# Order of five places in a fused convolution and expert kernel: weight loads, a copy, a residual, a quad's sum, two accumulators

### Which function is being tuned?

```python
x = x + deformable_conv(ln_c(x))        # x: (8, 64, 16, 16), normalized over channels
t = to_tokens(x)                        # 256 tokens of 64 channels for each image
t = t + experts(ln_t(t))
# deformable_conv: a 3x3 convolution gives offsets (py, px) and attention logits for 8 groups x 9 taps
off  = conv2d(x, w_off, b_off);  attn = softmax(conv2d(x, w_attn, b_attn), over the 9 taps)
samp = bilinear_sample(x of the group, base_y + off_y, base_x + off_x)
out  = einsum('bgnkhw,bgkhw,ognk->bohw', samp, attn, w_out) + b_out
# experts: top 2 of 16
probs = softmax(x @ gate_w + gate_b);  top 2, renormalized -> dispatch (tokens x 16)
hidden = silu(x @ w1[e]) * (x @ w2[e])                  # 64 -> 128, for every expert e
out = sum over e of dispatch[:, e] * (hidden @ w3[e])   # 128 -> 64
```

### What was edited?

Five places. (1) w_pos is loaded second on the SyncE queue and w_xl third on ScalarE's queue, behind the small constants, which now go first; before, w_xl was second on SyncE's and w_pos third on ScalarE's. (2) ScalarE copies tile 1's column positions ("centres") one step earlier, ahead of the second part of tile 0's column weights. (3) Tile 0's residual and statistics stand ahead of pick 6; only its y stays behind. (4) Tile 0's last quad of experts is scaled by one VectorE operation and added by GpSimd, where four chained VectorE operations added it onto the base; GpSimd writes tile 0's result. With it the product hid of step 5 stands ahead of the rest of tile 1's routing. (5) Tile 1's last eight experts go through two accumulators in turn, the base is merged into one of them, and a last addition joins the two.

```diff
--- before.py
+++ after.py
@@ -48,7 +48,7 @@
 
 
 EXPERT_STEPS = tuple((0, QUAD * q, QUAD) for q in range(QUADS)) + ((1, 0, 4), (1, 4, 4), (1, 8, 4), (1, 12, 2), (1, 14, 2))
-WHOLE = {0: (0, 1, 2), 1: (4, 5, 6)}
+WHOLE = {0: (0, 1, 2, 3), 1: (4, 5)}
 
 WARM = (20, 5, 4, 4)
 WGT_BUFS = 4
@@ -184,7 +184,7 @@
         total = sb("total", [P, TILES, QUAD, C])
         pair_sum = sb("pair_sum", [P, TILES, 2, C])
         base = sb("base", [P, TILES, C])
-        partial = sb("partial", [P, TILES, QUAD - 1, C])
+        partial = sb("partial", [P, 2, C])
         result = sb("result", [P, TILES, C])
 
         banks = ctx.enter_context(nc.psum_tensor("banks", [P, 8, 512], F32))
@@ -265,6 +265,8 @@
         s_acc = sem("s_acc")
         s_total = sem("s_total")
         s_sum = sem("s_sum")
+        s_merge = sem("s_merge")
+        s_result = sem("s_result")
 
         block = ctx.enter_context(nc.Block())
 
@@ -307,7 +309,7 @@
         @block.sync
         def _(sp):
             sp.dma_start(x_tok[:], x_tokens).then_inc(s_x, 16)
-            sp.dma_start(wxl[:], w_xl).then_inc(s_wxl, 16)
+            sp.dma_start(wp[:], w_pos).then_inc(s_wp, 16)
             sp.wait_ge(s_wxl, 16)
             sp.dma_start(w12[0:C], w1).then_inc(s_w1, 16)
             sp.dma_start(w12[C:P], w2).then_inc(s_w2, 16)
@@ -316,7 +318,10 @@
             sp.dma_start(gw[:], gate).then_inc(s_gate_in, 16)
             sp.dma_start(gb[:], gate_bias).then_inc(s_gate_in, 16)
             for j in range(TILES):
-                sp.wait_ge(s_acc, expert_reads(len(EXPERT_STEPS) if j else WHOLE[1][0]))
+                if j == 0:
+                    sp.wait_ge(s_sum, 2)
+                else:
+                    sp.wait_ge(s_result, 1)
                 sp.dma_start(out[:, j, :], result[:, j, :]).then_inc(s_stored, 16)
             sp.wait_ge(s_stored, 16 * TILES)
 
@@ -399,22 +404,25 @@
 
                 j = EXPERT_STEPS[q][0]
                 pool.wait_ge(s_acc, expert_reads(q + 1))
-                if q == WHOLE[j][2]:
-                    pool.wait_ge(s_total, 3 * j + 2)
+                pool.wait_ge(s_total, {1: 0, 2: 2, 3: 3, 5: 5}[q])
                 nc.gpsimd.tensor_tensor(total[:, j], total[:, j], scaled[q % 2][:], ALU.add).then_inc(s_total, 1)
 
             def add_residual(j):
 
-                pool.wait_ge(s_total, 3 * j + 1)
                 pool.wait_ge(s_norm2[j], NORM2["x1"])
+                if j == 0:
+                    pool.wait_ge(s_total, 1)
+                else:
+                    pool.wait_ge(s_acc, expert_reads(WHOLE[1][0] + 1))
                 nc.gpsimd.tensor_tensor(total[:, j, 0], total[:, j, 0], x1[:, j], ALU.add).then_inc(s_total, 1)
 
             def sum_total(j):
 
-                pool.wait_ge(s_total, 3 * j + 3)
+                pool.wait_ge(s_total, (4, 6)[j])
                 nc.gpsimd.tensor_tensor(pair_sum[:, j], total[:, j, 0:2], total[:, j, 2:4], ALU.add).then_inc(s_sum, 1)
                 pool.wait_ge(s_sum, 2 * j + 1)
-                nc.gpsimd.tensor_tensor(base[:, j], pair_sum[:, j, 0], pair_sum[:, j, 1], ALU.add).then_inc(s_sum, 1)
+                nc.gpsimd.tensor_tensor(result[:, 0] if j == 0 else base[:, 1], pair_sum[:, j, 0], pair_sum[:, j, 1],
+                                        ALU.add).then_inc(s_sum, 1)
 
             token_deviation(0)
             gate_exp(0)
@@ -422,11 +430,11 @@
             add_scaled(1)
             add_residual(0)
             add_scaled(2)
+            gate_exp(1)
+            add_scaled(3)
             sum_total(0)
-            gate_exp(1)
+            add_residual(1)
             add_scaled(5)
-            add_residual(1)
-            add_scaled(6)
             sum_total(1)
 
         @block.vector
@@ -668,9 +676,10 @@
             pick(3)
             pick(4)
             pick(5)
+            for step in ("x1", "stats", "moments", "eps"):
+                residual_norm(0, step)
             pick(6)
-            for step in ("x1", "stats", "moments", "eps", "y"):
-                residual_norm(0, step)
+            residual_norm(0, "y")
             pick(7)
             pick(8)
             for step in route_steps[:ROUTE["gdif"]]:
@@ -690,31 +699,42 @@
                 j, first, n = EXPERT_STEPS[q]
                 dve.wait_ge(s_eo, q + 1)
                 dve.wait_ge(s_route[j], ROUTE["disp"])
+                if q == 3:
+                    dve.wait_ge(s_total, 1)
                 if q == 5:
-                    dve.wait_ge(s_total, 1)
-                if q == 6:
-                    dve.wait_ge(s_total, 3)
+                    dve.wait_ge(s_total, 4)
                 dst = total[:, j] if q == WHOLE[j][0] else scaled[q % 2][:]
                 nc.vector.tensor_tensor(
                     dst, banks[:, EO_BANK + q % 2, 0:QUAD * C].rearrange("p (i c) -> p i c", c=C),
                     disp[:, j, first:first + n].unsqueeze(2).broadcast_to([P, QUAD, C]), ALU.mult).then_inc(s_acc, 1)
 
-            def finish_experts(q):
+            def add_experts(q):
 
                 j, first, n = EXPERT_STEPS[q]
                 dve.wait_ge(s_eo, q + 1)
                 for i in range(n):
                     e = first + i
-                    k = e - (E - QUAD)
-                    if k == 0:
-                        dve.wait_ge(s_sum, 2 * j + 2)
-                        before = base[:, j]
-                    else:
-                        dve.wait_ge(s_acc, expert_reads(q) + i)
-                        before = partial[:, j, k - 1]
-                    after = result[:, j] if k == QUAD - 1 else partial[:, j, k]
-                    nc.vector.scalar_tensor_tensor(after, banks[:, EO_BANK + q % 2, C * i:C * (i + 1)],
-                                                   disp[:, j, e:e + 1], before, ALU.mult, ALU.add).then_inc(s_acc, 1)
+                    src = banks[:, EO_BANK + q % 2, C * i:C * (i + 1)]
+                    if q == 6 and i < 2:
+                        nc.vector.tensor_scalar(partial[:, i], src, disp[:, j, e:e + 1], None,
+                                                ALU.mult).then_inc(s_acc, 1)
+                        continue
+                    dve.wait_ge(s_acc, expert_reads(q) + i - 1)
+                    if q == 7 and i == 0:
+                        dve.wait_ge(s_merge, 1)
+                    nc.vector.scalar_tensor_tensor(partial[:, i % 2], src, disp[:, j, e:e + 1], partial[:, i % 2],
+                                                   ALU.mult, ALU.add).then_inc(s_acc, 1)
+
+            def merge_base():
+
+                dve.wait_ge(s_sum, 4)
+                dve.wait_ge(s_acc, expert_reads(7))
+                nc.vector.tensor_tensor(partial[:, 0], partial[:, 0], base[:, 1], ALU.add).then_inc(s_merge, 1)
+
+            def store_sum():
+
+                dve.wait_ge(s_acc, expert_reads(len(EXPERT_STEPS)))
+                nc.vector.tensor_tensor(result[:, 1], partial[:, 0], partial[:, 1], ALU.add).then_inc(s_result, 1)
 
             hidden(0)
             for step in route_steps[ROUTE["gdif"]:]:
@@ -731,24 +751,26 @@
             for step in route_steps[:ROUTE["hot1"]]:
                 route(1, step)
             hidden(4)
-            finish_experts(3)
+            scale_experts(3)
+            hidden(5)
             for step in route_steps[ROUTE["hot1"]:]:
                 route(1, step)
-            hidden(5)
             scale_experts(4)
             hidden(6)
             scale_experts(5)
             hidden(7)
-            scale_experts(6)
+            add_experts(6)
             hidden(8)
-            finish_experts(7)
-            finish_experts(8)
+            merge_base()
+            add_experts(7)
+            add_experts(8)
+            store_sum()
 
         @block.scalar
         def _(act):
+            act.dma_start(cst[:], small).then_inc(s_cst, 16)
             act.dma_start(img_c[C:C + GRID, :], positions).then_inc(s_grid, 16)
-            act.dma_start(cst[:], small).then_inc(s_cst, 16)
-            act.dma_start(wp[:], w_pos).then_inc(s_wp, 16)
+            act.dma_start(wxl[:], w_xl).then_inc(s_wxl, 16)
 
 
             act.wait_ge(s_xt, 1)
@@ -843,9 +865,9 @@
             hat_columns(0, 0)
             copy_windows()
             row_weights("b")
+            copy_centres()
             abs_columns(0, 1)
             hat_columns(0, 1)
-            copy_centres()
             evacuate(0)
             evacuate(1)
             abs_columns(0, 2)
```

### Where does the old version spend its time?

How to read it: one execution, slowest core, us unless ns; L and a number is a source line. 1 busy time by engine, 2 the same in 40 slices (tenths; PEclk the granted TensorE clock), 3 DMA queues, 4 the chain that set the end, 5 groups by cost and what they waited for, 6 DMA issues and landing times.

```text
span 58.7 us, 2075 instructions; the slowest of 8 cores (58.1 to 58.7 us)
## 1 busy us (share of the span) xinstructions
PE 49.8 (85%) x811; PEld 42.4 (72%) x811; DVE 42.7 (73%) x154; ACT 29.9 (51%) x68; POOL 24.6 (42%) x41
## 2 busy tenths in 40 slices
PE   2999699977959999999999977999999999498300
PEld 1777399845948988988989867996897979286200
DVE  4744649998999899995452849499978998965360
ACT  0440402799999999976996351157045223423000
POOL 5249001913999895798000030011034780028600
PEclk9999999999999999999999999999999999999995
DMA  0696259989300000000000000000000000100001
GB/s 0 79 62 204 94 84 263 223 182 330 125 3 0 11 0 0 0 0 11 6 0 0 11 0 0 0 0 0 11 0 0 0 17 0 22 0 6 0 0 22
DMA packets 1554, 2.59 MB, mean 44 GB/s; under 512 B 772, under 2 KB 1160, under 8 KB 1416
## 3 DMA queue, kind: packets, MB, share of 16 engines
q1 hardware_dynamic: 1248, 2.25, 17.9%
q10 hardware_dynamic: 296, 0.21, 1.1%
HBM read 2.39 MB, written 0.07 MB: 42 GB/s over the span
## 4 chain that ended last, share of the span: by engine, by line
PE 35%; DVE 30%; DMA 9%; ACT 8%; issue 7%; POOL 4%; ACTq 2%; POOLq 1%; DVEq 0%
PE banks L983 17%; PE banks L964 11%; DMA wp<-in_w_pos 9%; DVE hid L685 5%; DVE samp L566 4%; DVE partial L716 3%; ACT wgt_t L789 3%; PE banks L1062 2%; POOL rstd L378 2%; PE banks L926 1%; DVE scaled L698 1%; POOL total L404 1%; DVE gdif L609 1%; PE banks L1047 1%; DVE hrow L487 1%
## 5 line engine op out<-in xcount | busy, mean ns | idle before, releaser
L566 DVE COPY_PREDICATED samp<-beyond,banks 128x128 f32<-128x128 uint32 x36 | 10.8, 302 | 4.9 <-ACT samp L781 3.9
L983 PE MATMUL banks<-win,wgt_t 128*64 128x80 f32 x288 | 11.9, 236 | 0.3 <-ACT wgt_t L789 0.3
L983 PEld LDWEIGHTS banks<-win,wgt_t 128*64 128x64 f32 x288 | 10.5, 137 | 1.8 <-issue 1.2
L964 PE MATMUL banks<-ident,wgt 128*128 128x128 f32 x72 | 9.9, 280 | 1.0 <-ACT wgt_t L789 0.7
L883 ACT ACTIVATE silu<-banks 128x512 f32<-128x512 f32 (+1 forms) x9 | 5.0, 550 | 10.8 <-PE banks L1047 9.7
L789 ACT ACTIVATE wgt_t<-banks 128x512 f32<-128x512 f32 x18 | 9.8, 590 | 1.2 <-PE banks L964 1.2
L285 POOL TENSOR_TENSOR wgt<-wrow,hcol 128x1024 f32<-128x1024 f32 x5 | 9.6, 1933 | 1.3 <-ACT hcol L824 1.1
L1047 PE MATMUL banks<-y_ch,w12s 64*128 64x128 f32 x128 | 9.6, 285 | 0.0
L964 PEld LDWEIGHTS banks<-ident,wgt 128*128 128x128 f32 x72 | 7.7, 141 | 2.2 <-POOL wgt L285 0.9
L1047 PEld LDWEIGHTS banks<-y_ch,w12s 64*128 64x128 f32 x128 | 8.1, 187 | 0.4
L899 PE MATMUL banks<-warm 128*128 128x256 bf16 x33 | 6.5, 368 | 1.1 <-DVE warm L434 1.1
(11 more groups left out here) (105 smaller groups left out, 62.2 us busy)
## 6 DMA issues: line engine op xcount, KB each, us to landing
w12s<-in_w SPq DMA_DIRECT2D x2, 512.0 KB, 6.4
w3s<-in_w SPq DMA_DIRECT2D x1, 512.0 KB, 8.5
wxl<-in_w_xl SPq DMA_DIRECT2D x1, 360.0 KB, 5.4
wp<-in_w_pos ACTq DMA_DIRECT2D x1, 180.0 KB, 5.4
wo<-in_w_out SPq DMA_DIRECT2D x1, 160.0 KB, 7.1
x_tok<-in_x SPq DMA_DIRECT2D x1, 64.0 KB, 2.1
out_tokens<-result SPq DMA_DIRECT2D x2, 32.0 KB, 1.4
cst<-in_small ACTq DMA_DIRECT2D x1, 20.0 KB, 5.4
```

Of the source, the lines that this page charges most:

```text
L566: nc.vector.copy_predicated(samp[:, 2 * n:2 * n + 2].rearrange("p u g c -> p (u g) c"), past[:, 2 * G * n:2 * G * (n + 1), v - 1].unsqueez ...
L964: last = nc.tensor.transpose(banks[:, TR_BANK + u % 2, P * a:P * (a + 1)], wgt[n % WGT_BUFS][:, g:g + 2].rearrange("p g r w -> p (g r w)") ...
L983: last = nc.tensor.matmul(slots[half, :, 0:CW], wgt_t[u % EVAC_BUFS][:, a, half], win[:, a], start=True, stop=True)
```

### What were the times without the change?

| | |
|---|---|
| time, median of 3 runs (lowest to highest) | 60.45 us (60.29 to 60.50) |
| the profiled execution's own time | 60.47 us |
| its span, slowest core (all cores) | 58.7 us (58.1 to 58.7) |
| busy: TensorE matmul / VectorE / ScalarE / GpSimd | 49.8 / 42.7 / 29.9 / 24.6 us |
| chain of waits: TensorE / VectorE / DMA / ScalarE / GpSimd | 35% / 30% / 9% / 8% / 4% of the span |
| the load of wp in that chain | 9% of the span |
| wxl (360 KB) and wp (180 KB), median from issue to landing | 5.4 and 5.4 us |
| one predicated copy of a pick / one product hid (nine) | 302 / 622 ns on average |
| mean granted TensorE clock, slowest core | 0.988 |

### What was predicted before the run?

VectorE and TensorE together were taken to carry the chain of waits, so gains add: front 0.6, residual 0.3, experts 1.2, sum 2.1 us. 60.45 - 2.1 = 58.35, rounded to 58.4 us, range 57.8 to 59.2.

### What happened to the run time?

The kernel now needs 3.7% less time.

| | before | changed |
|---|---|---|
| time, median (lowest to highest, 6 runs each) | 60.45 us (60.29 to 60.68) | 58.27 us (58.06 to 58.36) |
| ratio of the runs | | 0.9629, 95% interval 0.9606 to 0.9652 |
| span of the slowest core | 58.7 us | 56.5 us |
| TensorE matmul / VectorE / ScalarE / GpSimd busy | 49.8 / 42.7 / 29.9 / 24.6 us | 50.3 / 42.5 / 29.8 / 24.7 us |

A forecast was written before the change was run, and what follows sets the result against it.

The forecast's parts named there:

- First convolution: Front: with wp loaded earlier, the shifted images become the limit on its start, giving up to 0.7 us; 0.6 taken.
- The late load of wxl: Front: wxl, now last and wanted about 0.9 us after wp, was expected around 7.2 us, barely in time.
- GpSimd's earlier start through the centre copy: The earlier centre copy lets GpSimd start its builds sooner, but VectorE is full there; nothing counted.
- Residual of tile 0 ahead of pick 6: GpSimd's root hides behind pick 6; y comes some 0.35 us earlier, out of TensorE's idle 0.66; 0.3 us taken.
- Experts: Last expert steps: fewer chained operations, hid 5 not waiting for routing, no 0.92 us wait for the base; 1.2 us taken.
- The terms: VectorE from dispatch weights, about 50.5 us: scalings 0.84, three hid 1.35, eight multiply-adds 2.3, additions 0.5, ending near 55.5.
- TensorE's idle 0.84 us ahead of step 5's products: Experts: this idle time was to shrink, as hid of step 5 no longer waits for the routing; no separate size.

### Why was the prediction right in total and wrong in one term?

The prediction was 58.4 us and the time is 58.27, a gain of 2.18 us, where the sum said 2.1. The main cause is the end of the kernel, the last expert steps: with the changes there alone the kernel took 59.09 us against 60.39, 1.30 of the 2.18 us. Most of that, 0.96 us, comes from the new order of tile 1's last eight experts, for with tile 0's last quad and the routing order alone it took 60.05. VectorE now multiplies experts 8 to 11 into two accumulators of its own while GpSimd still sums the base (the residual and the first eight experts), and the base is merged at 53.10 us, 0.12 us after it is ready. Before, the base held the first twelve experts, was ready at 55.37 us, and the first of the four chained multiply-adds waited 0.92 us for it. How much of the 0.96 us is the shorter base, and how much the second accumulator, no run tells apart.

- **First convolution, 0.6 us forecast: wrong.** The step said that with wp, the convolution's first weights, loaded earlier the shifted images are the next limit. With the loads alone exchanged the kernel took 60.23 us against 60.39, a gain of 0.16 us. The next limit was not the images but five filler matmuls that TensorE runs between the transposition of x and the convolution. They took 0.71 to 1.27 us from core to core, in the kernel before too, and on the slowest core they end at about 6.9 us, half a microsecond after the image is there. The start moved from 7.13 to 6.91 us. With one filler in place of five TensorE waits for the image's copy instead, the last core starts at 6.59 us, and the changed kernel takes 57.96 us instead of 58.27 (with overlapping intervals). The fillers' line stood in the timeline of before, ending at 6.60 us on the slowest core; on four other cores the convolution's matmuls show no wait for wp and started as the fillers ended, at 6.50 to 6.93 us. The slowest core's view alone did not show that.
- **The late load of wxl: right, with room.** It was expected at 7.2 us, barely in time; on the slowest core it had landed by 6.67, and TensorE wanted it at 7.59.
- **GpSimd's earlier start through the centre copy, nothing forecast: nearly right.** With the copy back in its old place the changed kernel took 58.35 us, 0.08 more and within the spread; by the traces it is worth 0.29 us at the products of group 2 and 0.13 us behind group 4. The reason given, that VectorE is full there, is what takes the rest back.
- **Residual of tile 0 ahead of pick 6, 0.3 us forecast: mechanism right, size low.** Alone it gave 59.91 against 60.39 us, 0.48 us. The interval of that run (0.21 to 0.58 us) would allow 0.3 too; the traces decide it, for the 0.48 us is the whole fall of TensorE's wait ahead of the transposition of y, from 0.66 to 0.18 us, and with this change alone it fell to 0.17 us. The forecast put y 2.19 us behind the end of the output convolution (35.11 - 0.35 = 34.76 against 32.57 us) and took 0.3 of the 0.35; in the trace it is 2.06 us behind (34.27 against 32.21). VectorE's operations start a little before the one ahead is recorded as ended: pick 6 has 1.30 us, and y starts 1.21 us after it. That may be what the 0.35 left out; the forecast does not say how it was worked out.
- **Experts, 1.2 us forecast: right in total, 1.30 measured; one reason for it did not carry it.** The forecast named the freed VectorE first and the wait for the base second. The scaled quad and hid of step 5 ahead of the routing gave only 0.34 us alone; VectorE then waited 1.18 us for the base, longer than before, since scaling, addition, two sums and four chained multiply-adds follow one another whatever else VectorE has to do. Once most of that chain is gone, VectorE is nearly the only limit, as was said: from the dispatch weights to the last result it is busy 4.18 of 54.57 - 49.79 = 4.78 us, where before it was busy 4.17 of 6.36, and it waits 0.20 us for ScalarE. The terms gave 5.0: the eight multiply-adds took 1.81 us where 2.3 was said, and the three hid 1.51 where 1.35 was said. The forecast that TensorE's idle 0.84 us ahead of step 5's products shrinks came true, but 0.55 us of idle time appeared ahead of step 6's.

So the closeness of the total is in part luck: by the medians, 0.44 us too much at the front was made up by 0.18 us too little at the residual, 0.1 at the experts, and about 0.1 at the centre copy. The parts measured alone make 1.30 + 0.48 + 0.16 + 0.08 = 2.02 us; the missing 0.16 us of the 2.18 is within what the intervals leave open.

### What carries over to other kernels?

When a load that ends a wait is brought forward, look for the next limit in the engine's own queue, filler work included, and on every core: the slowest core's profile shows only the limit of that core. A chain that crosses two engines (scale, add, sum, sum, multiply-add four times) was shortened little by giving one of them less to do (0.34 us); it was shortened by sending less work through it, doing the rest apart on one engine, and merging late (0.96 us more). Work with a long latency on another engine, such as the root on GpSimd, belongs ahead of independent work of its consumer, not right ahead of the consumer.

### What did the runs show of the hardware?

Additions of GpSimd hold up some of VectorE's short operations whose data lie in SBUF alone. A cast of two values took 0.17 us beside GpSimd's exponential of one element, and 0.35 us beside an addition of 128 x 128, ending with it; two comparisons of 16 values took 0.26 and 0.39 us. In the changed kernel a subtraction of one element took 0.16 us with GpSimd idle and 0.50 us beside an addition of 128 x 256. A search for the eight largest of 16 values (0.18 us), also in SBUF alone, was not lengthened beside an addition, nor was a multiplication that reads PSUM (0.42 us). For the comparisons and the subtraction, which read two SBUF inputs, that agrees with the Trainium skill, GPSIMD Engine Reference, section Specifications: GpSimd shares its SBUF interfaces with VectorE, with contention for VectorE's instructions that have two SBUF inputs or run in a two-port mode. The cast has one input, and no run shows in which mode it ran. Here it cost nothing in the end: a later wait for ScalarE shrank from 0.52 to 0.21 us, and the time was 58.17 us with the two extra additions and 58.27 without. Whether the same hold-up, present in the kernel before, was worth anything there was not tried apart.
